# Expert stages: a GpSimd clearing in front of each group of four first-choice scatters

## The diff under test

GpSimd clears a buffer of its own that nobody reads, 128 x 1024 f32, in front of each group of four scatters of first choices, behind a drain; with 32 scatters that is eight times per expert stage. Groups 1 and 2 belong to the first quarter, 3 and 4 to the second, and so on.

```diff
         wr = sb("wr", [P, EXPERTS])
+        pause = sb("pause", [P, 1024])
         ident = sb("ident", [P, P])
...
                     if k == 0:
                         pool.wait_ge(placed, b + 1)
                     for j in range(tiles):
+                        if k == 0 and j % GROUP_OF == 0:
+                            pool.drain()
+                            pool.memset(pause[:], 0.0)
                         if k == 1 and j % GROUP_OF == 0:
                             behind_lists(0, 2 * b + j // GROUP_OF)
                         pool.indirect_dma_start(slots, ...)
```

## What the kernel has to compute

```python
logits = xf @ gate_w.T
probs = jax.nn.softmax(logits, axis=-1)
top_p, top_i = jax.lax.top_k(probs, K)                    # K = 2
w = top_p / (jnp.sum(top_p, axis=-1, keepdims=True) + 1e-09)
capacity = int(CAPACITY_FACTOR * T / E)                   # 1.25 * 4096 / 8 = 640
oh = jax.nn.one_hot(top_i, E, dtype=jnp.int32)
rank = jnp.cumsum(oh, axis=0) - 1
my_rank = jnp.sum(rank * oh, axis=-1)
keep = (my_rank < capacity).astype(w.dtype)
comb = jnp.einsum('tk,tke->te', w * keep, oh.astype(w.dtype))
for e in range(E):
    g = jax.nn.silu(xf @ gate_proj_w[e].T)
    u = xf @ up_proj_w[e].T
    y = g * u @ down_proj_w[e].T
    out = out + comb[:, e:e + 1] * y
```

## Where the time went without the edit

| what | before |
|---|---|
| median of 3 timed runs | 1665.48 us (1664.41 to 1668.37) |
| profiled execution: own time / span | 1671.75 us / 1669.7 us |
| busy: PE / DVE / ACT / POOL | 1202.3 / 917.7 / 684.6 / 569.1 us |
| first-choice scatters, first stage | 479.2 to 525.7 us |
| first-choice scatters, second stage | from 1426.7 us |
| L1018, all 128 scatters | 123.3 us busy, mean 963 ns |

### One profiled run, no edit

How to read it: one execution, slowest core, us unless ns; L and a number is a source line. 1 busy time by engine, 2 the same in 40 slices (tenths; PEclk the granted TensorE clock), 3 DMA queues, 4 the chain that set the end, 5 groups by cost and what they waited for, 6 DMA issues and landing times. The chain is left out here.

```text
span 1669.7 us, 25946 instructions
## 1 busy us (share of the span) xinstructions
PE 1202.3 (72%) x9148; PEld 815.0 (49%) x9230; DVE 917.7 (55%) x2043; ACT 684.6 (41%) x1199; POOL 569.1 (34%) x618
## 2 busy tenths in 40 slices
PE   3489698697452879047899989998999994349660
PEld 1268477486352868022444434443444433348660
DVE  4558567565262324358877666666677733513242
ACT  4334344243031334022566646664756673114330
POOL 3523423414255533562150024002500002553445
PEclk8689789798555989557999989999999997569885
DMA  7300100000202333210100010010001002133333
GB/s 275 130 1 2 39 1 1 26 2 26 67 26 85 91 97 104 72 32 24 53 7 14 1 52 1 14 35 19 7 8 33 8 1 67 34 104 95 94 86 93
DMA packets 102686, 80.44 MB, mean 48 GB/s; under 512 B 9120, under 2 KB 93344, under 8 KB 102176
## 3 DMA queue, kind: packets, MB, share of 16 engines
q1 hardware_dynamic: 94368, 61.97, 12.6%
q0 software_dynamic: 8192, 16.79, 3.5%
HBM read 36.52 MB, written 38.01 MB: 45 GB/s over the span
## 5 line engine op out<-in xcount | busy, mean ns | idle before, releaser
L1911 DVE TENSOR_REDUCE att_mx<-att_ps 128x1 f32<-128x512 f32 (+3 forms) x608 | 383.0, 659 | 158.4 <-PE att_ps L1797 86.3
L1672 ACT ACTIVATE att_prob<-att_ps 128x1024 f32<-128x1024 f32 (+3 forms) x384 | 297.7, 810 | 209.9 <-PE att_ps L1813 108.9
L1794 PE MATMUL att_ps<-att_kT,att_q1T 128*128 128x512 bf16 (+3 forms) x715 | 216.3, 338 | 29.9 <-DVE att_mx L1911 16.9
L1810 PE MATMUL att_ps<-att_q2T,att_kT 128*128 128x512 bf16 (+3 forms) x739 | 184.3, 327 | 11.4 <-issue 7.4
L1794 PEld LDWEIGHTS att_ps<-att_kT,att_q1T 128*128 128x128 bf16 x768 | 72.0, 98 | 202.6 <-DVE att_mx L1911 144.5
L1824 PE MATMUL att_pso<-att_prob,att_v 128*32 128x512 f32 (+3 forms) x1536 | 164.9, 501 | 2.1 <-issue 1.2
L1305 DVE TENSOR_TENSOR moe_hid<-moe_gated,moe_ps_u 128x256 f32<-128x256 f32 (+1 forms) x128 | 62.1, 486 | 179.0 <-ACT moe_gated L1086 143.4
L1018 POOL DMA_INDIRECT slots<-moe_rows,moe_place_i x128 | 123.3, 963 | 106.1 <-ACT moe_ys L1076 40.2
L1564 POOL CAST att_qm_rows<-att_nm 128x32 bf16<-128x32 f32 x48 | 15.7, 327 | 358.8 <-DVE att_nm L1920 354.6
L1086 ACT ACTIVATE moe_gated<-moe_ps_g 128x256 f32<-128x256 f32 (+1 forms) x128 | 55.9, 438 | 101.3 <-PE moe_ps_u L1155 73.2
L1810 PEld LDWEIGHTS att_ps<-att_q2T,att_kT 128*128 128x128 bf16 x768 | 72.0, 98 | 49.3 <-ACT att_prob L1672 11.3
(11 more groups left out here) (291 smaller groups left out, 2535.4 us busy)
## 6 DMA issues: line engine op xcount, KB each, us to landing
slots<-fw_zeros SPq DMA_DIRECT2D x2, 5120.0 KB, 28.6
moe_xs<-slots SPq DMA_DIRECT2D x32, 320.0 KB
results<-moe_ys SPq DMA_DIRECT2D x32, 192.0 KB
results<-moe_ys SPq DMA_DIRECT2D x32, 128.0 KB
att_kT<-att_kT_all SPq DMA_DIRECT2D x64, 64.0 KB
fw_xb<-in_x SPq DMA_DIRECT2D x16, 128.0 KB, 2.4
fw_xc<-in_x SPq DMA_DIRECT2D x16, 128.0 KB, 2.7
x<-fw_xo SPq DMA_DIRECT2D x16, 128.0 KB, 2.0
```

Of the source, the lines that this page charges most:

```text
L1672: nc.scalar.activation(prob[(2 * n + pair) % 4][:, :, 0:size], pair_scores(pair, size), ACT.Exp, scale=SCORE_SCALE).then_inc(exp_done, 1)
L1794: last = nc.tensor.matmul(scores[:, k], q1T[t % 2][:, j * P:(j + 1) * P], kT[t][h + k][:, 512 * c:512 * c + size], start=not masked_at_onc ...
L1810: last = nc.tensor.matmul(scores[:, h], kT[t][2 * pair + h][:, i * P:(i + 1) * P], q2T[t % 2][:, first:first + size], start=not masked_at_ ...
L1911: nc.vector.reduce_max(mx[:, c, j, h:h + g], ps1[unit % 2][:, 0:g * size].rearrange("p (g n) -> p g n", g=g), AX.X).then_inc(max_done, 1)
```

## A guess before measuring

GpSimd's first-choice scatter chain was taken to bound each expert stage; eight pauses cost 10 us per stage, the hole absorbing four, leaving +5 per stage, +10 over two: 1675.5 us, range 1670 to 1687.

## Timing with the edit

New time over old: 1.0093, so slower.

| what | before | after |
|---|---|---|
| median, 10 timed runs each | 1668.13 us (1662.19 to 1674.38) | 1683.58 us (1677.06 to 1687.41) |
| ratio, 95% interval | | 1.0093 (1.0072 to 1.0115) |
| profiled execution: span | 1669.7 us | 1683.0 us |
| granted clock of TensorE, mean | 0.840 | 0.839 |
| busy, POOL | 569.1 us | 584.2 us |

The change costs 15.5 us. GpSimd's 16 clearings are 15.2 us of its busy time, and its idle time around the scatters is the same within 3 us. That looks as if the clearings were the whole price. The timeline shows larger terms of both signs, and their sum only happens to be about as much.

A forecast was written before the change was run, and what follows sets the result against it.

The forecast's parts named there:

- What bounds the stage: Both expert stages: all other engines wait for the first-choice scatters; the first list's load goes out when all 32 have landed.
- The price of a pause: GpSimd, eight per stage: clearing 0.952 us plus estimated 0.3 us for drain and issue, about 1.25 us each, 10 us per stage.
- The hole: GpSimd idles 6.32 us (second stage 6.26) after the sixteenth scatter, because VectorE's places for the third quarter are late.
- the pauses free it: VectorE's instructions get through in the pauses, places come earlier, GpSimd alone decides: +3.7 us per stage, +7.4 in all.
- the hole absorbs its four pauses: In-between case, taken as forecast: four pauses ahead of the hole fit into it, four behind cost 5 us per stage, +10 in all.
- the hole moves back: VectorE goes on only when the sixteenth scatter is over, so the hole shifts: +10 us per stage, +20 in all.
- The other side: Pauses free VectorE and cost 0.8 us each with everything; time stays at 1665.7 us; chance of within 0.3% 0.13.

## Looking back

### Why the direction was right and the size wrong

The main cause of the 15.5 us: GpSimd's chain of 32 first-choice scatters sets when the first list of an expert stage can be loaded, and eight pauses (a drain and a clearing each) make that chain 7 x 2.35 + 0.45 = 16.9 us longer per stage. 6.0 us of that come back because a hole in the chain closes (GpSimd had stood 6.32 us in front of the third quarter, where an ordinary gap is 0.30), which leaves 11.0 / 10.9 us ahead of the lists in the first / second stage. Another 5 us per stage come back in the first block of the first list. What is left is 6.2 + 5.6 us at the stages' first results and 13.3 us over the span of the profiled executions. The timed rise is 15.5 us, with an interval of 12 to 19 (0.72 to 1.15% of 1668).

*What bounds the stage.* The prediction said that all other engines wait for the first-choice scatters, and that the load of the first list hangs on the last of them. Confirmed: with all eight pauses the 32nd scatter ended 11 us later and TensorE's first transpose of a list came 11 us later, in both stages.

*The price of a pause: the step that failed.* The prediction said that one costs about 1.25 us: 0.952 for the clearing, from a row, and 0.3 estimated for drain and issue. It measured 2.35 us. With the clearings taken out and the drains kept, a drain alone cost 1.88 us between two scatters (2.18 us idle instead of 0.30), and the kernel was still 0.65% slower than before. Four fifths of a pause are the drain. The 0.3 rested on no row of a drain; it is as long as the gap between two scatters without one, so the drain itself was put at about nothing. The likely reason for its price is that a drain waits until the scatter is really over, and that the scatter's row of 0.96 us ends before that; no run shows the wait itself. The Trainium skill, page Perfetto Trace Analysis, section "DMA Instruction — SWDGE (GPSIMD)", says that the profiler's end is the moment of the last descriptor written, and that the core finishes the instruction only after it. The 1.55 us between a scatter's row and the clearing's row agree with that in kind.

*The hole.* The prediction saw that VectorE was late with the third quarter's places for no work of its own, and offered three outcomes: the pauses free it (+7.4 us in all), the hole absorbs its four pauses (+10), the hole moves back (+20). It took the middle, and this step failed too. The first happened: VectorE began to work out the third quarter's places (its third `moe_rank`) 18.5 us behind the first quarter's instead of 27.2, and GpSimd never waited for places again. With the pauses only among the last sixteen scatters the hole stayed, and GpSimd waited 7.16 us; with one pause in front of the ninth scatter it was gone. So a gap inside the first sixteen scatters is what frees VectorE. At the measured price this outcome is 16.9 - 6.0 = 10.9 us per stage (11.0 / 10.9 in the traces), three times the 3.7 that the prediction had for it and twice the 5 of its middle one. The hole gave back 6.0 and not the 6.3 of the prediction, since the ordinary 0.30 between two scatters stays.

*What was missing.* ScalarE stood for 4.6 us in the first block of the first list before, and for 1.1 to 1.2 us after: 3.5 us less. TensorE, which had stood 2.76 us behind that wait, had then run its first twelve down-projection matmuls in 2.76 us at a granted clock of 0.50, and ran them in 1.50 us at 1.00 after. Together some 5 us per stage came back, 10 us in all, and the prediction had no term for either. Without them the measured price would have given +22 us. So it was luck that +10 came as near to 15.5 as it did: the low price and the missing term partly cancelled. Of the 8 us between the forecast 1675.5 and 1683.58, 2.65 are the kernel before, which ten runs put at 1668.13 and the prediction's three at 1665.48.

*The other side.* The prediction said that the time could stay at 1665.7 if the pauses freed VectorE and cost 0.8 us each. They did free it, but cost three times that.

Is the closed hole real, or only in profiled executions? If it were there only while the profiler records, the timed runs would pay 2 x 16.9 = 34 us, or 24 with the 10 us of the first blocks given back. They paid 12 to 19. In the same way pauses in quarters one and two alone would have to cost 2 x 7.5 = 15 us in timed runs, or 5 with the 10 given back, and measured -2.8 us (-7.3 to +1.7). So the timed runs very likely have the hole too.

What holds VectorE is not settled. The facts: in the kernel before it begins to stumble some eleven scatters into the unbroken run (gaps of 0.59, 2.29, 0.47 and 1.20 us, then 4.21) and goes on 3.04 us after the sixteenth has ended (2.98 in the second stage). That is later than GpSimd itself needs: in nearly all pauses the clearing behind the drain started some 1.55 us after the scatter's row. The clearest rival was the supply of instructions. The transfers of the kernel before in the window 492.6 to 502.4 us, all queues:

```profile
## 3 DMA queue, kind: packets, MB, share of 16 engines
q0 software_dynamic: 207, 0.39, 12.5%
```

There are only the scatters' packets; no packet of the two queues of kind "instruction" runs in the hole, nor in the ten microseconds ahead of it. VectorE went on at 502.44 without one, so it was not a block of instructions that it stood for, neither one on its way nor one still to start. The Trainium skill, page Runtime: NRT & Kernel Launch, section "Instruction fetch mechanics", says that each sequencer fetches its instructions in blocks by a DMA queue of its own. The trace has only two queues of that kind for all engines, and both are silent there.

ScalarE's wait in the first block is open as well. It stood in both stages with no pause and with one, and in neither with four or eight, wherever these lay; a run of 24 scatters right ahead of the block did not bring it back. It resembles the hole in one thing: in the kernel before it ends 2.74 / 2.70 us after GpSimd's second group of second-choice scatters has ended. What in four pauses removes it was not tried.

### What to carry to other kernels

Price a drain by the operation that it stands behind: behind a scatter issued by GpSimd it cost 1.88 us, and the clearing of 128 x 1024 f32 that followed it added 0.47. Where GpSimd's chain gates a stage, look at the gaps in that chain first: a gap that closes pays for part of an insertion, but one pause in front of the ninth scatter closed the same 6 us as eight did, for 2.5 to 3.0 us instead of 16.9. Its timed gain, a ratio of 0.9978 (0.9950 to 1.0006), was not clear of noise. And count from an event just in front of the change when traces are compared: the first `moe_rank` lay anywhere from 471.7 to 481.0 us in these traces, more than most of the effects.

### What the runs showed of the hardware

- A scatter's row (0.96 us, 0.30 us of issue) is not all of its cost on GpSimd: a drain behind it keeps the next one off for 2.18 us.
- A clearing behind a drain is almost hidden: of its 0.95 us only 0.47 lengthened the gap between two scatters.
- TensorE lost its higher clock after a wait: in the first block before it stood 2.76 us, was granted 0.50 soon after, and its next twelve down-projection matmuls took 2.76 us; after the change, without that stand, they took 1.50 us at 1.00.
- Unbroken runs of scatters on GpSimd hold up VectorE, though no operation of it there waits for them: its longest gap was 4.2 and 6.4 us in the kernel before and 6.9 us in both stages with pauses in quarters three and four. A gap of 2.2 us after every fourth scatter was enough to prevent it, and a single one of 2.8 to 3.3 us behind the eighth left only short gaps later, the longest 1.60 us.
